# Masks behind a job's score products, zeros multiplied at the start, and the weight splits rearranged

### What does this kernel compute?

```python
q = (x @ w_q.T).reshape(b, s, NH, HD).transpose(0, 2, 1, 3)
k = (x @ w_k.T).reshape(b, s, NH, HD).transpose(0, 2, 1, 3)
score = jnp.einsum('bhqd,bhkd->bhqk', q, k) * scale
mask = jnp.triu(jnp.ones((s, s), dtype=bool), k=1)
score = jnp.where(mask, -jnp.inf, score)
attn = jax.nn.softmax(score, axis=-1)
...
sh = jax.nn.silu(x @ sw_gate) * (x @ sw_up) @ sw_down
```

### What does the change do?

The products of all heads of a max job come first and the masks after them. TensorE multiplies a tile of zeros 14 times ahead of everything and 5 times between the first transposes and the first qkv products; the zero tile is GpSimd's first memset. The subtraction of wqkv's high part goes from GpSimd to VectorE, behind the first normalization. The raw shared weights lie in the other probs buffer, so the split of the first queries and keys does not have to wait for their subtraction; their high and low parts are made in two halves at later places of ScalarE's and VectorE's order.

```diff
-        swgu_raw = probs[1][:, S * 2:S * 2 + KH * 2 * FS].rearrange("p (k f) -> p k f", k=KH)
+        swgu_raw = probs[0][:, 0:KH * 2 * FS].rearrange("p (k f) -> p k f", k=KH)
...
+            nc.gpsimd.memset(zero_b[:, :], 0.0).then_inc(pool_init, 1)
             nc.gpsimd.memset(qs[:, :, :, :].bitcast(f32), 0.0).then_inc(pool_init, 1)
...
-            nc.gpsimd.memset(zero_b[:, :], 0.0).then_inc(pool_init, 1)
             nothing = pool.to_reg(0.0)
-            pool.wait_ge(wqkv_loaded, 16)
-            for k in range(KH):
-                pool.wait_ge(wqkv_high, k + 1)
-                nc.gpsimd.tensor_tensor(wqkv_sb[1][:, k, :], wqkv_raw[:, k, :], wqkv_sb[0][:, k, :], ALU.subtract).then_inc(wqkv_ready, 1)
...
+            def idle_zeros(z, n):
+                for _ in range(n):
+                    mm(z[:, S:2 * S], zero_b[:, :], zero_b[:, None, :].to_broadcast([P, S // P, P]), start=True, stop=True)
+
+            pe.wait_ge(pool_init, 1)
+            idle_zeros(ps[3], 14)
             pe.wait_ge(const_loaded, 16)
...
+                    for n, hh in enumerate(heads):
+                        mm(z[:, n * stride:n * stride + keys], QT[:, 2 * c + hh // 2, t * P:t * P + P],
+                           KT[hh % 2][:, 2 * c + hh // 2, 0:keys], start=n % both == 0, stop=False)
                     for first in range(0, len(heads), both):
-                        for n in range(first, first + both):
-                            hh = heads[n]
-                            mm(z[:, n * stride:n * stride + keys], QT[:, 2 * c + hh // 2, t * P:t * P + P],
-                               KT[hh % 2][:, 2 * c + hh // 2, 0:keys], start=n == first, stop=False)
                         last = mm(diagonal[:, first:first + both, :], ident_b[:, :], tri_b[:, None, :].to_broadcast([P, both, P]),
                                   start=False, stop=True)
...
             for i in range(2):
                 transposed(ph, 0, i)
+            idle_zeros(ps[3], 5)
             pe.wait_ge(wqkv_ready, 2)
...
+            def shared_high(k):
+                go(swgu_sb[0][:, k, :], swgu_raw[:, k, :], ACT.Copy).then_inc(swgu_high, 1)
...
                 for t in (2, 3):
                     qkv(ph, b, t)
+                    if not shared and t == 2:
+                        shared_high(1)
...
             for i in range(2):
                 transposed(Phase("start"), i)
-            act_e.wait_ge(split_loaded, 32)
-            for k in range(KH):
-                go(swgu_sb[0][:, k, :], swgu_raw[:, k, :], ACT.Copy).then_inc(swgu_high, 1)
-            act_e.wait_ge(const_ready, 5)
             for t in range(2):
                 qkv(Phase("start"), 0, t)
+            act_e.wait_ge(split_loaded, 32)
+            shared_high(0)
...
                     keys(1)
+                    shared_low(1).then_inc(const_ready, 1)
                     keys(2)
...
             first_norm(0)
+            for k in range(KH):
+                dve.wait_ge(wqkv_high, k + 1)
+                v.tensor_tensor(wqkv_sb[1][:, k, :], wqkv_raw[:, k, :], wqkv_sb[0][:, k, :], ALU.subtract).then_inc(wqkv_ready, 1)
+            for i in range(2):
+                transposed_low(Phase("start"), 0, i)
             dve.wait_ge(const_loaded, 16)
...
+            dve.wait_ge(pool_init, 10)
+            for t in range(2):
+                split(Phase("start"), t, link)
             dve.wait_ge(split_loaded, 32)
             link(v.tensor_copy(wr_sb[0][:, :, :], wr_raw))
             v.tensor_tensor(wr_sb[1][:, :, :], wr_raw, wr_sb[0][:, :, :], ALU.subtract)
-            for k in range(KH):
-                dve.wait_ge(swgu_high, k + 1)
-                last = v.tensor_tensor(swgu_sb[1][:, k, :], swgu_raw[:, k, :], swgu_sb[0][:, k, :], ALU.subtract)
-            last.then_inc(const_ready, 1)
-            dve.wait_ge(pool_init, 10)
-            dve.wait_ge(const_ready, 5)
-            for t in range(2):
-                split(Phase("start"), t, link)
+            shared_low(0)
```

More of the change, by code:

```diff
@@ L382, in _ @@
             zeros = act[SC - 1][:, 0:H]
-            sp.wait_ge(pool_init, 7)
+            sp.wait_ge(pool_init, 8)
             for a in acc_dram[0:2]:
@@ L472, in _ @@
             nc.gpsimd.memset(V[:, :, :], 0.0).then_inc(pool_init, 1)
-            pool.wait_ge(pool_init, 3)
+            pool.wait_ge(pool_init, 4)
             nc.gpsimd.memset(ks[:, :, :, MROW:MROW + 4].bitcast(f32), 1.0).then_inc(pool_init, 1)
@@ L695, in batch @@
                 if not shared:
-                    pe.wait_ge(const_ready, 5)
+                    pe.wait_ge(const_ready, 4)
                 for t in range(TB):
@@ L765, in batch @@
                     pe.wait_ge(late_loaded, 48)
+                    pe.wait_ge(const_ready, 5)
                 if ahead:
@@ L968, in batch @@
                     act_e.wait_ge(empty_written, 16)
+                    act_e.wait_ge(const_ready, 5)
                 else:
@@ L1047, in _ @@
             act_e.wait_ge(const_loaded, 16)
-            act_e.wait_ge(pool_init, 5)
+            act_e.wait_ge(pool_init, 6)
             for i in range(2):
                 transposed(Phase("start"), i)
-            act_e.wait_ge(split_loaded, 32)
-            for k in range(KH):
-                go(swgu_sb[0][:, k, :], swgu_raw[:, k, :], ACT.Copy).then_inc(swgu_high, 1)
-            act_e.wait_ge(const_ready, 5)
             for t in range(2):
                 qkv(Phase("start"), 0, t)
+            act_e.wait_ge(split_loaded, 32)
+            shared_high(0)
             batch(Phase("first"), 0, False, True)
@@ L1258, in transposed_low, with shared_low @@
                                 hT[0][:, :, tiles], ALU.subtract).then_inc(drained[ph.slot("hT", i)], 1)
+            def shared_low(k):
+                dve.wait_ge(swgu_high, k + 1)
+                return v.tensor_tensor(swgu_sb[1][:, k, :], swgu_raw[:, k, :], swgu_sb[0][:, k, :], ALU.subtract)
             def batch(ph, b, shared, ahead):
@@ L1417, in _ @@
             v.tensor_copy(tri_b[:, :], setup[:, K_TRI - K_SETUP:K_TRI - K_SETUP + P]).then_inc(const_ready, 1)
-            for i in range(2):
-                transposed_low(Phase("start"), 0, i)
+            dve.wait_ge(pool_init, 10)
+            for t in range(2):
+                split(Phase("start"), t, link)
             dve.wait_ge(split_loaded, 32)
```

### What did one profiled run look like?

The page is one execution under the profiler, slowest core; times in us unless marked ns, Lnnn a source line. Parts: engine busy times, 40 slices in busy tenths (PEclk is TensorE's granted clock), DMA queues, the critical chain, the costliest instruction groups (busy, mean ns, idle before and its releaser), DMA issues.

```text
span 561.5 us, 9142 instructions
## 1 busy us (share of the span) xinstructions
PE 513.6 (91%) x3048; PEld 376.5 (67%) x3048; DVE 351.6 (63%) x1066; ACT 265.0 (47%) x493; POOL 195.0 (35%) x283
## 2 busy tenths in 40 slices
PE   1999988899998999999899999999999899999983
PEld 0866647597666888766688876678677566776531
DVE  6587745758769674876967488566651344444137
ACT  2555762265774335577432557752321444444114
POOL 6112330210433741042274103247137155664502
PEclk9999999999999999999999999999899999999988
DMA  8991000000000210000021060077320499877684
GB/s 283 362 375 39 2 0 1 2 0 1 1 2 11 100 70 0 0 0 0 7 72 58 1 243 16 1 211 231 112 77 17 132 292 306 167 136 197 88 267 150
DMA packets 42980, 56.57 MB, mean 101 GB/s; under 512 B 4391, under 2 KB 33997, under 8 KB 42816
## 3 DMA queue, kind: packets, MB, share of 16 engines
q1 hardware_dynamic: 35264, 47.59, 26.1%
q0 software_dynamic: 7680, 8.53, 8.2%
HBM read 34.34 MB, written 26.35 MB: 108 GB/s over the span
## 4 chain that ended last, share of the span: by engine, by line
PE 53%; DVE 14%; DMA 8%; issue 4%; ACT 3%; DVEq 0%; POOL 0%; ACTq 0%; POOLq 0%; SPq 0%
PE ps L580 10%; PE ps L624 5%; PE ps L650 5%; PE ps L845 4%; PE ps L602 4%; PE ps L664 3%; DMA acc_dram<-V,tok 3%; PE ps L675 3%; PE ps L859 3%; DMA acc_dram<-act_sb,tok 2%; PE ps L775 2%; DVE stats L1150 2%; PE ps L703 2%; PE ps L626 2%; DMA OT<-slots_dram 2%
## 5 line engine op out<-in xcount | busy, mean ns | idle before, releaser
L1286 DVE TENSOR_REDUCE mx<-ps 128x4 f32<-128x1024 f32 (+2 forms) x96 | 95.6, 1041 | 23.3 <-PE ps L626 22.7
L512 POOL TENSOR_SCALAR_AFFINE_SELECT probs<-probs 128x256 f32<-128x256 f32 x128 | 50.7, 408 | 144.0 <-ACT probs L985 129.5
L490 POOL DMA_INDIRECT slots_dram<-xn,slot x64 | 63.1, 987 | 37.4 <-issue 37.4
L985 ACT ACTIVATE probs<-ps 128x896 f32<-128x896 f32 x64 | 57.6, 918 | 13.6 <-PE ps L650 11.4
L624 PE MATMUL ps<-KTe,QT 128*128 128x256 f32 (+3 forms) x128 | 46.3, 369 | 0.6 <-ACT KTo L960 0.6
L624 PE MATMUL ps<-KTo,QT 128*128 128x256 f32 (+3 forms) x128 | 45.8, 364 | 0.0
L626 PE MATMUL ps<-tri_b,ident_b 128*128 128x128 bf16 (+2 forms) x176 | 44.7, 254 | 0.0
L845 PE MATMUL ps<-weights,act_sb 128*128 128x352 f32 x128 | 43.2, 460 | 0.2 <-ACT act_sb L1075 0.2
L664 PE MATMUL ps<-probs,V 128*32 128x128 f32 (+3 forms) x512 | 38.6, 436 | 1.3 <-POOL probs L512 1.3
L580 PE MATMUL ps<-xnT_high,swgu_high 128*128 128x512 f32 x88 | 39.1, 444 | 0.2
L913 ACT ACTIVATE probs<-ps 128x512 f32<-128x512 f32 x20 | 12.0, 598 | 55.0 <-PE ps L580 54.9
(11 more groups left out here) (186 smaller groups left out, 1149.3 us busy)
## 6 DMA issues: line engine op xcount, KB each, us to landing
weights<-in_wgu SPq DMA_DIRECT2D x32, 352.0 KB, 5.6
slots_dram<-probs SPq DMA_DIRECT2D x1, 4352.0 KB, 21.2
acc_dram<-act_sb SPq DMA_DIRECT2D x2, 2176.0 KB, 21.7
OT<-slots_dram SPq DMA_DIRECT2D x32, 136.0 KB, 3.7
weights<-acc_dram SPq DMA_DIRECT2D x8, 512.0 KB, 8.3
weights<-in_wd SPq DMA_DIRECT2D x20, 192.0 KB, 5.5
probs<-in_wd SPq DMA_DIRECT2D x12, 192.0 KB, 4.9
acc_dram<-probs SPq DMA_DIRECT2D x4, 512.0 KB, 3.1
```

The lines of the kernel that those rows point to most:

```text
L490: nc.gpsimd.indirect_dma_start(slots_dram, bass.IndirectOffsetOnAxis(ap=slot[:, t, k:k + 1].bitcast(u32), axis=0), xn[:, t, :], None, boun ...
L512: last = nc.gpsimd.affine_select(out=v, in_=v, compare_op=ALU.is_ge, fill=nothing, base=0, pattern=[[0, 2], [1, P]], channel_multiplier=-1)
L985: o = go(pA[c % 2][:, heads[0], :], z[:, 0:896], ACT.Exp)
L1286: v.tensor_reduce(mx[:, t, 4 * c + heads[0]:4 * c + heads[0] + n], z, AX, ALU.max).then_inc(drained[ph.slot("max", c, i)], 1)
```

### How long did it take before?

| | before |
|---|---|
| time, median of 3 runs | 561.86 us (560.38 to 562.85) |
| the profiled execution | 563.26 us, span 561.5 us |
| TensorE busy | 513.6 us (91%) |
| VectorE busy | 351.6 us (63%) |
| ScalarE busy | 265.0 us (47%) |
| GpSimd busy | 195.0 us (35%) |
| score products for the maxima (L624) | 46.3 + 45.8 us, 256 products |
| masks (L626) | 44.7 us, 176 products |
| TensorE on the chain that ended last | 53% |

### What was predicted before the run?

TensorE was taken to bound the kernel nearly throughout, with the path into the first query, key and value products bounding the start. 561.9 - 3.2 (start) - 3.0 (masks) gave about 555.7 us, range 551.5 to 559.8.

### Did it help?

Run time went down by 0.54%.

| | before | after |
|---|---|---|
| time, median of 20 runs each | 560.31 us (557.69 to 562.85) | 558.09 us (553.11 to 562.47) |
| ratio | | 0.9946 (0.9922 to 0.997) |
| the profiled execution | 563.26 us, span 561.5 us | 560.15 us, span 558.4 us |
| mean granted clock of it | 0.980 | 0.974 |

The change makes the kernel 0.54% faster (1 - 0.9946, interval 0.3 to 0.8%): 3.0 us by this ratio, which compares means, and 2.2 us by the medians. Two later sets of the same program gave 0.9899 (0.9846 to 0.9953) and 0.9948 (0.9917 to 0.9978). Such ratios leave out disturbed executions, the medians do not: one of 38 of the changed kernel, and three of twelve of the kernel with the masks alone, further down, whose profiled execution is one of them.

What follows compares the result with a forecast made beforehand.

Steps and rivals of the forecast that it cites:

- The start's terms, 1.8 + 2.6 - 0.6: Kernel start: earlier first product, faster first twenty-four products, less displaced subtraction; written as about 3.6 us, weighted to 3.2.
- First product at 12.7 us by ending the collision: Kernel start: with GpSimd silent, normalization ends near 10.2 and the first product starts near 12.7 instead of 14.50, saving 1.8 us.
- 2.6 us from a TensorE that is fast before its first product: First qkv products: if the zeros make TensorE fast beforehand, the first twenty-four products save another 2.6 us.
- 0.6 us for the displaced subtraction of the shared weights: Second half, moved behind a key drain: 1.6 us of VectorE on a busy stretch, partly absorbed by idle time; 0.6 charged.
- 0.07 us for each two-head job, 4.5 us of TensorE, of which 3 count: Score jobs: masks back to back remove one bare weight load per job, in 64 jobs; reductions and negated maxima limit it.
- that the rest of the time stays as it was: Whole kernel: only 3.2 us for the start and 3.0 us for the masks were taken off 561.9; nothing else changes.

### Why was the prediction right, and where it was off?

The main cause of the measured gain: the start of the kernel is 3.5 us shorter, because GpSimd no longer subtracts while VectorE normalizes (1.7 us of it, first product at 12.81 us instead of 14.50) and because the zeros make TensorE fast earlier (the forty-eight qkv products before the first transpose of queries in 9.25 us instead of 11.05). The masks' new order gives 2.2 us more over sixteen groups. Why only 2.2 of these 5.7 us are in the medians, 3.0 in the means: the changed kernel spent more time at half of TensorE's clock. Its mean clock in these 20 executions was 0.9785, where 52 later ones of the kernel before had 0.986, and 0.001 of mean clock goes with 0.40 us, so the difference is worth 3.0 us (less what is bookkeeping, as said at the end of this section). The time at half clock comes mostly in stretches of about 3.5 us at the batches' ends, which are there in some executions and not in others of the same program. Two profiled executions of the changed kernel, one with three such stretches by the third batch's end and one with none, were 3.6 and 8.9 us ahead of the one before (with two) by its last attention group, and spanned 558.4 and 552.7 us.

**Where the time would end, 555.7 us within 551.5 to 559.8.** The measured 558.09 us lies inside, 2.4 us above the likeliest. The gain was forecast as 6.2 us from 561.9, and 2.2 were measured, from 560.31: the median of the kernel before over 20 runs was 1.6 us below that of its first three. That the time came so near is in part luck: the starting point was 1.6 us too high, and time at half clock behind the start, for which the sum had no term, took 2 to 3 us the other way. The start's terms, 1.8 + 2.6 - 0.6, make 3.8 and not the 3.6 that was written; the range is wide enough for both.

**First product at 12.7 us by ending the collision.** Right: 12.81. With only the splits moved, four normalizations took 1.38 us instead of 4.42, and a subtraction of 2 x 768 columns on VectorE 1.82 us where 1.7 was expected. In the kernel before, GpSimd's two subtractions ran 3.61 us in the same stretch. The Trainium skill, "SBUF — State Buffer", section "SBUF: two separate sides", says that the port pair the two engines share is an exclusive lock held for the whole instruction, so that the loser blocks. The traces agree: in the kernel before, one normalization took 1.89 us beside a subtraction of 1.85, and one with GpSimd silent takes 0.35 (1.38 / 4).

**2.6 us from a TensorE that is fast before its first product.** Right where TensorE was fast in time. In one later execution of the changed kernel the five zeros took 1.24 us, the four first products 1.17, and the forty-eight qkv products 8.5 us (12.81 to 21.34), 2.5 less than the 11.05 before; with zeros and without the masks' new order they took 8.55 (13.16 to 21.71). The saving lies nearly all in the first twenty-four, as forecast. In its first profiled execution the five zeros took 1.96 us, the granted clock was at half from 11.2 to 14.5 us, and the saving was 1.8. Without any zeros it was 0.3. The Trainium skill, "TensorE: Matmul & The Clock Gate", section "What's actually happening", says that the number of slow products at a kernel's start differs between runs of one kernel; three executions of the changed kernel agree, with 6.09, 6.14 and 4.66 us for the same fourteen zeros.

**0.6 us for the displaced subtraction of the shared weights.** Mis-sized: it costs under 0.15 us. The lead was 3.50 us at the fourth tile's queries and 3.57 at the first negated maxima, and without the masks' order 3.84 and 3.70. The 1.62 us that it takes on VectorE fall into waits that were there.

**0.07 us for each two-head job, 4.5 us of TensorE, of which 3 count.** The size was right (a job of 512 keys went from 0.72 to 0.64 us), the share was not: 2.2 us came through, 0.14 for a group whose four such jobs free about 0.3. Most of the rest went into waits. TensorE's lines over the whole execution, before (busy time, mean ns of one, then how long TensorE sat idle ahead of them and for whom):

```profile
L624 PE MATMUL ps<-KTe,QT 128*128 128x256 f32 (+3 forms) x128 | 46.3, 369 | 0.6 <-ACT KTo L960 0.6
L650 PE MATMUL ps<-QT,KTe 128*128 128x512 f32 (+3 forms) x128 | 34.4, 350 | 2.2 <-ACT QT L998 2.2
L636 PE MATMUL ps<-ident_r,negmax 128*128 128x128 f32 x64 | 10.3, 284 | 4.5 <-DVE negmax L1321 4.4
```

and after:

```profile
L628 PE MATMUL ps<-KTe,QT 128*128 128x256 f32 (+3 forms) x128 | 44.5, 360 | 1.2 <-ACT KTo L973 1.0
L655 PE MATMUL ps<-QT,KTe 128*128 128x512 f32 (+3 forms) x128 | 34.4, 350 | 2.8 <-ACT QT L1012 1.9
L641 PE MATMUL ps<-ident_r,negmax 128*128 128x128 f32 x64 | 10.3, 283 | 5.2 <-DVE negmax L1338 5.2
```

TensorE sits idle 0.6, 0.6 and 0.7 us longer ahead of its score products of the first pass, of the second pass and of the transposes of the negated maxima, 1.9 us in all, with the masks' order alone 1.6, without it 0.3. The largest share is for VectorE's negated maxima (4.4 to 5.2). VectorE's reductions, 1.04 us each on average and six a group, stand ahead of the negated maxima, and they did not become shorter.

**The step that failed: that the rest of the time stays as it was.** The sum took parts off one time, and had no term for the clock behind the start. Over 134 executions of six kernels 0.001 of mean clock went with 0.40 us, and their mean clocks ran from 0.970 to 0.992, some 9 us by that slope. The mean of the changed kernel over all three sets was 0.9806 against 0.9860, 2.2 us. Read at one clock, the change is worth 6.0 us (standard error 0.3), near the forecast 6.2; in that sum the masks were 0.8 us too high, and the start, counted as 3.2, gave 3.5 to 4.4, of which 0.45 went again in the second batch.

After the batches a lead shrinks and comes back. GpSimd's 32 scatter-adds of the experts went from first to last in 81.8 us in the kernel before, in 81.7 with the masks alone and in 82.2 to 84.0 in the six executions with moved splits, which is 0.4 to 2.2 us of their lead. But from the last expert's metadata to the end of the span the kernel before took 40.7 us and the masks alone 40.8, and those six 38.0 to 39.5, 1.2 to 2.7 less. From the first expert's metadata to the end all eight executions lie between 121.6 and 123.3 us (before: 123.2), so this stage takes no lead away on balance. Why its two parts trade time was not isolated.

Still open is whether the change itself brings half-clock time. Its three sets had mean clocks of 0.9785, 0.9863 and 0.9806, and the kernel with the zeros but without the masks' order 0.9825; the kernels without zeros lay at 0.984 and above. Part of that is bookkeeping: with zeros a slow stretch at the start is recorded as a drop (0.66 from 10 to 15 us, which is 3.4 us at half clock and takes 0.003 off the mean of the span), without them the equally slow start reads 1.00. For the same reason the levels at one clock favour the kernels with zeros by up to about a microsecond. That the zeros always bring the stretch at the first batch's end is refuted: three of four profiled executions with zeros lack it. Whether they make it likelier is not settled, as none of the four without zeros has it.

### What carries over to other kernels?

Where VectorE and GpSimd run side by side on SBUF, sum the durations of like instructions with and without the neighbour; moving the small subtraction onto the engine that it had blocked gave 1.7 us, though it added 1.8 us of work there. Gather products that share a stationary tile behind those that do not, but count only what the engine that drains them lets through. When a change is worth less than a per cent, compare executions at the same granted clock, and look at several: here one stretch at half clock costs as much as a whole part of the change.

### What did the runs show that was not expected?

The clock fell without an idle stretch of TensorE just ahead of it. In the changed kernel's first profiled execution TensorE was at work without a gap from 200.71 us on; the 24 router products of 34 columns, 0.11 us apart, ran from 202.92 to 205.5, and the clock halved at their end until about 209. In another execution of it the same products, equally spaced, were followed by none. Fourteen products of zeros took 6.09, 6.14, 5.29 and 4.66 us in four executions with the same start at 1.78 us. The eight transposes behind them took 1.32, 1.32, 1.94 and 1.31 us, and 1.94 in both kernels without zeros whose VectorE is as early; where it was 1.94 with zeros, the granted clock had fallen to 0.50 at 9.5 us. So products of zeros do bring the engine to full rate, at a moment that differs from run to run, and it can fall again before the work begins.

The collision came back where it costs nothing. The first half of the shared weights' subtraction, 1.82 us on VectorE from 20.64 us, stretched GpSimd's copy of the keys at 20.93 us to 1.79 us, where others take 0.40. The first transposes of the keys still follow those of the queries by 0.84 us, before and after.
